# A routed decoder layer on one core: bias adds on GpSimd, token groups of 14 and 14 tiles, reordered ranks and exponential

### What does this kernel compute?

```python
x = x + proj_b                                           # self-attention, u = 1 block
n = layernorm(x)
q, k, v = n @ Wq.T + bq, ctx @ Wk.T + bk, ctx @ Wv.T + bv
x = x + softmax(q @ k.T / sqrt(128)) @ v                 # per batch, 64 x 64
h = layernorm(x)
rw = softmax(h @ router_w.T)                             # 32 experts
vals, idx = top_k(rw, 2)
for e in range(32):                                      # each token meets its two experts
    x = x + w_masked[:, e:e+1] * h @ expert_weights[e]
```

### What was edited?

GpSimd instead of VectorE adds `proj_b` to the token tiles of quads 1 to 7: four quads before its first scatter and three between scatters. The two groups have 14 tiles each, so the first has 15 pieces and the second 15 (before: 14 and 16). The ranks and row numbers of a quad are computed ahead of the residual of the attention, and the scatters of a tile wait for that tile's normalisation alone. The tables of the second group are made within the pipeline. ScalarE's exponential for the gates of the routed quads stands behind piece 18 instead of piece 23, and VectorE's copies 24 and 28 stand ahead of the two combinations that they followed. The last routed quad is combined and written tile by tile.

```diff
-GROUP_QUADS = [range(3), range(3, ROUTED)]
-GROUP_TILES = [range(quads[0] * TQ, (quads[-1] + 1) * TQ) for quads in GROUP_QUADS]
+GROUP_TILES = [range(14), range(14, ROUTED * TQ)]
+GROUP_END = [(ts[-1] // TQ) for ts in GROUP_TILES]
...
+            def add_proj_bias(q):                                    # gpsimd
+                pool.wait_ge(x_in[load_of(X_LOADS, q)], 16)
+                pool.tensor_tensor(xres[:, tiles(q), :], xres[:, tiles(q), :],
+                                   projb_t.unsqueeze(1).to_broadcast([P, TQ, D]), ALU.add).then_inc(x1_done, 1)
+            for q in range(1, NQ - 3):
+                add_proj_bias(q)
             for q in range(ROUTED):
+                if q in (1, 2, 3):
+                    add_proj_bias(q + NQ - 4)
...
+            for j in range(TQ):
+                t = (ROUTED - 1) * TQ + j
                 for k in range(TOPK):
+                    pool.indirect_dma_start(yg[:, t, k, :], None, yrows[1],
+                                            bass.IndirectOffsetOnAxis(ap=yidx[:, t, k:k + 1], axis=0)
+                                            ).then_inc(yg_last[j][k], 16)
...
-                if n == GROUP_START[1] + 9:                          # scalar
+                if n == 18:
                     act.wait_ge(lin_done, 2)
                     act.activation(lexp[:, 0:ROUTED * TQ, :], lexp[:, 0:ROUTED * TQ, :], ACT.Exp).then_inc(lexp_done, 1)
...
-                if a is not None:                                    # vector, in a step
-                    add_proj_bias(a)
-                    last = norm_stats(a, 0)
+                if d is not None and d < ROUTED:
+                    dve.wait_ge(rank_ps, d + 1)
+                    dve.tensor_tensor(pick[:, :, :, :], hot[:, tiles(d), :, :],
...
+                    dve.tensor_copy(ridx[:, tiles(d), :], row_all[:, tiles(d), :]).then_inc(ridx_done, 1)
...
+                if d == GROUP_END[1]:
+                    chunk_ends(1)
+                    chunk_tables(1)
...
             gate_sums(1, slice(0, ROUTED * TQ))                      # vector, behind the steps
+            dve_copy(24)
             dve.wait_ge(gate_done, 2)
             combine(0)
-            dve_copy(24)
             dve_copy(26)
+            dve_copy(28)
             combine(1)
-            dve_copy(28)
...
-            for q in range(5, ROUTED):
-                combine(q)
+            combine(5)
+            for j in range(TQ):
+                t = (ROUTED - 1) * TQ + j
+                for k in range(TOPK):
+                    dve.wait_ge(yg_last[j][k], 16)
...
+                    dve.scalar_tensor_tensor(xres[:, t, :], yg[:, t, k, :], gate[:, t, k:k + 1], xres[:, t, :],
+                                             ALU.mult, ALU.add).then_inc(last_done if k else last_half_done, 1)
```

More of the change, by code:

```diff
@@ L281, in decoder_layer @@
         half_done, res_done = sem("half_done"), sem("res_done")
+        last_half_done, last_done = sem("last_half_done"), sem("last_done")
+        yg_last = [[sem(f"yg_last{j}_{k}") for k in range(TOPK)] for j in range(TQ)]
         xn_last_ps, xn_last_done, w_two_done, w_last_done = (
@@ L347, in wait_copied @@
         def wait_copied(eng, n):
[L349 to L352, removed]
+            if by_vector(n):
+                eng.wait_ge(xcT_dve_done, sum(by_vector(m) for m in range(n + 1)))
             else:
-                eng.wait_ge(xcT_act_done, (n - FRONT_PIECES) // 2 + 1)
+                eng.wait_ge(xcT_act_done, sum(not by_vector(m) for m in range(n + 1)))
         def t_bank(n):
@@ L425, in _ @@
                     load(n)
-            for q in [*range(4), NQ - 1, *range(4, ROUTED)]:
+            for q in [*range(4), NQ - 1, *range(4, ROUTED - 1)]:
                 if q < ROUTED:
@@ L477, in _ @@
                                                 xn[:, t, :], None).then_inc(scat[g], 16)
[L478 to L483, removed]
+            for g in range(NGRP):
+                pool.wait_ge(yidx_done, g + 1)
+                for s in range(RING):
+                    pool.wait_ge(y_out[s], stores_of(s, GROUP_PIECES[g][-1] + 1))
+                for q in range(ROUTED - 1):
+                    for k in range(TOPK):
+                        for t in range(q * TQ, (q + 1) * TQ):
+                            if t in GROUP_TILES[g]:
+                                pool.indirect_dma_start(yg[:, t, k, :], None, yrows[g],
+                                                        bass.IndirectOffsetOnAxis(ap=yidx[:, t, k:k + 1], axis=0)
+                                                        ).then_inc(yg_in[q][k], 16)
+            for j in range(TQ):
+                t = (ROUTED - 1) * TQ + j
                 for k in range(TOPK):
[L485 to L488, removed]
+                    pool.indirect_dma_start(yg[:, t, k, :], None, yrows[1],
+                                            bass.IndirectOffsetOnAxis(ap=yidx[:, t, k:k + 1], axis=0)
+                                            ).then_inc(yg_last[j][k], 16)
         @block.scalar
@@ L533, in act_copy @@
                 act.wait_ge(xcT_ps, n + 1)
-                act.wait_ge(y_ps, n - 3)
+                wait(act, y_ps, n - 3)
                 act.activation(xcT[n % 4][:, :], t_bank(n)[:, :], ACT.Copy).then_inc(xcT_act_done, 1)
@@ L562, in _ @@
                         t = d * TQ + j
-                        last = act.activation(xn[:, t, :], xres[:, t, :], ACT.Identity,
-                                              bias=nmr[:, j:j + 1], scale=rstd[:, 1, i * TQ + j:i * TQ + j + 1])
-                    last.then_inc(xn_done, 1)
+                        act.activation(xn[:, t, :], xres[:, t, :], ACT.Identity, bias=nmr[:, j:j + 1],
+                                       scale=rstd[:, 1, i * TQ + j:i * TQ + j + 1]).then_inc(xn_done, 1)
+                if i == NQ:
+                    put(0)
+                    put(1)
                 if i == NQ + 1:
@@ L582, in _ @@
                     act.activation(xnT[:, :], pN[:, :], ACT.Copy).then_inc(xnT_done, 1)
+                if b is not None:
+                    act.wait_ge(logit_ps, b + 1)
+                    act.activation(logit[:, tiles(b), :], lg_ps, ACT.Copy).then_inc(logit_done, 1)
                 if p is not None:
@@ L588, in _ @@
                     norm_root(i + 1)
-                if b is not None:
-                    act.wait_ge(logit_ps, b + 1)
-                    act.activation(logit[:, tiles(b), :], lg_ps, ACT.Copy).then_inc(logit_done, 1)
+                if i == NQ:
+                    put(2)
             def scale_dense(e):
@@ L601, in scale_dense @@
                 last.then_inc(dense_scaled, 1)
-            for n in range(5, ALL_PIECES):
+            for n in range(FRONT_PIECES + 1, ALL_PIECES):
+                if n == GROUP_START[1]:
+                    act_copy(n + (n + 1) % 2)
                 if n % 2 == 1 and n + 2 in GROUP_PIECES[where(n)[0]]:
                     act_copy(n + 2)
-                if n == GROUP_START[1]:
-                    act_copy(n + 1)
                 put(n)
-                if n == 7:
+                if n == 6:
                     act.wait_ge(lin_done, 1)
                     act.activation(lexp[:, tiles(ROUTED), :], lexp[:, tiles(ROUTED), :], ACT.Exp).then_inc(lexp_done, 1)
-                if n == 12:
+                if n == 10:
                     act.wait_ge(xn_last_ps, 1)
                     act.activation(xnT[:, :], pR[:, :], ACT.Copy).then_inc(xn_last_done, 1)
-                if n == GROUP_START[1] + 9:
+                if n == 18:
                     act.wait_ge(lin_done, 2)
@@ L732, in chunk_places @@
                 dve.tensor_copy(yidx[:, gt, :], yidx_f[:, 0:gn, :]).then_inc(yidx_done, 1)
[L734 to L737, removed]
             def norm_stats(q, w):
-                dve.wait_ge(x2_done if w else x1_done, q + 1)
+                if w:
+                    dve.wait_ge(x2_done, q + 1)
+                elif q:
+                    dve.wait_ge(x1_done, q)
+                else:
+                    dve.wait_ge(x1_first, 1)
                 for j in range(TQ):
@@ L811, in dve_copy @@
                 dve.wait_ge(xcT_ps, n + 1)
-                if n >= 4:
-                    dve.wait_ge(y_ps, n - 3)
+                wait(dve, y_ps, n - 3)
                 dve.tensor_copy(xcT[n % 4][:, :], t_bank(n)[:, :]).then_inc(xcT_dve_done, 1)
-            add_proj_bias(0)
+            dve.wait_ge(x_in[load_of(X_LOADS, 0)], 16)
+            dve.tensor_tensor(xres[:, tiles(0), :], xres[:, tiles(0), :],
+                              projb_t.unsqueeze(1).to_broadcast([P, TQ, D]), ALU.add).then_inc(x1_first, 1)
             norm_stats(0, 0).then_inc(stat_done, 1)
@@ L845, in _ @@
                     dve_copy(4)
+                if d == GROUP_END[0] + 1:
+                    table_to_sbuf(0)
                 if norm_round(i):
@@ L882, in _ @@
                     dve.wait_ge(rstd_done, i + 1)
-                    wait(dve, xn_done, d)
```

(119 more changed lines are left out.)

68 lines of the change are left out of this document (29 added, 39 removed).

### What did one profiled run look like?

The page is one execution under the profiler, slowest core; times in us unless marked ns, Lnnn a source line. Parts: engine busy times, 40 slices in busy tenths (PEclk is TensorE's granted clock), DMA queues, the critical chain, the costliest instruction groups (busy, mean ns, idle before and its releaser), DMA issues.

```text
span 201.8 us, 4127 instructions
## 1 busy us (share of the span) xinstructions
PE 142.6 (71%) x1218; PEld 122.7 (61%) x1218; DVE 146.6 (73%) x648; ACT 103.9 (52%) x260; POOL 113.7 (56%) x134
## 2 busy tenths in 40 slices
PE   0897897877848978959891968815998969957000
PEld 0476665665727767858791867715898868957000
DVE  0987999999997979837657692049139999999820
ACT  2376878787835786456662253440546444534000
POOL 7000017777777777777700677777307777777710
PEclk9999999999995899999999699985999999978855
DMA  5699999931114774747678799983731323211530
GB/s 178 186 296 360 386 402 378 398 147 55 52 52 134 224 209 116 251 158 210 258 240 274 211 277 279 349 281 106 247 156 46 104 52 104 55 51 51 164 111 1
DMA packets 25062, 38.37 MB, mean 190 GB/s; under 512 B 3888, under 2 KB 11344, under 8 KB 25040
## 3 DMA queue, kind: packets, MB, share of 16 engines
q1 hardware_dynamic: 16800, 22.55, 34.6%
q0 software_dynamic: 3584, 7.35, 12.3%
q10 hardware_dynamic: 4656, 8.21, 11.0%
HBM read 20.27 MB, written 17.83 MB: 189 GB/s over the span
## 4 chain that ended last, share of the span: by engine, by line
DVE 27%; PE 20%; POOL 15%; issue 10%; ACT 9%; DMA 9%; SPq 4%; ACTq 2%; POOLq 1%; DVEq 0%
POOL yg L486 15%; DMA xc<-xrows 5%; DVE stats L743 4%; DVE xres L905 3%; SPq L419 3%; ACT yc L526 3%; PE pPT L1041 3%; PE pV L1041 2%; PE pO L1079 2%; DMA pack_a<-in_pack_a 2%; PE pXQ L998 2%; PE pN L1041 2%; DVE idx L853 2%; PE pPT L998 2%; DVE xres L805 2%
## 5 line engine op out<-in xcount | busy, mean ns | idle before, releaser
L475 POOL DMA_INDIRECT xrows<-xn,ridx x56 | 54.2, 967 | 41.7 <-DVE ridx L922 25.5
L486 POOL DMA_INDIRECT yg<-yrows,yidx x56 | 55.8, 996 | 36.1 <-DMA yrows<-yc 19.6
L805 DVE SCALAR_TENSOR_TENSOR xres<-yg,gate,xres 128x128 f32<-128x128 f32 x56 | 15.8, 346 | 3.7 <-DMA yg<-yrows,yidx 3.0
L1041 PE MATMUL pV<-W_all,xcT 128*128 128x128 f32 (+1 forms) x80 | 11.8, 294 | 7.3 <-DVE xcT L814 6.6
L1041 PEld LDWEIGHTS pV<-W_all,xcT 128*128 128x128 f32 x80 | 10.5, 205 | 7.9 <-DVE xcT L814 6.8
L563 ACT ACTIVATE xn<-xres,nmr,rstd 128x128 f32<-128x128 f32 x32 | 13.2, 482 | 2.0 <-DVE nmr L884 1.5
L743 DVE BATCH_NORM_STATS2 stats<-xres 128x6 f32<-128x128 f32 x64 | 13.9, 279 | 0.3
L1041 PE MATMUL pPT<-W_all,xcT 128*128 128x128 f32 (+1 forms) x88 | 12.4, 285 | 1.9 <-issue 1.0
L794 DVE TENSOR_TENSOR xres<-xres,scaled_y 128x512 f32<-128x512 f32 x16 | 11.1, 693 | 2.3 <-ACT scaled_y L599 1.0
L1041 PEld LDWEIGHTS pPT<-W_all,xcT 128*128 128x128 f32 x88 | 11.1, 197 | 2.7 <-issue 2.6
L1079 PE MATMUL pO<-v,probT 128*128 128x129 f32 x48 | 8.2, 310 | 4.8 <-ACT probT L552 4.8
(11 more groups left out here) (182 smaller groups left out, 382.2 us busy)
## 6 DMA issues: line engine op xcount, KB each, us to landing
yrows<-yc ACTq DMA_DIRECT2D x30, 256.0 KB, 2.8
xrows<-zeros SPq DMA_DIRECT2D x2, 2048.0 KB, 19.7
xc<-xrows SPq DMA_DIRECT2D x16, 256.0 KB, 3.5
xc<-xrows SPq DMA_DIRECT2D x56, 64.0 KB
out<-xres SPq DMA_DIRECT2D x8, 256.0 KB, 2.6
xrows<-xn,ridx POOLq DMA_INDIRECT x56
yg<-yrows,yidx POOLq DMA_INDIRECT x56, 2.7
ctxT<-in_ctx_T SPq DMA_DIRECT2D x3, 256.0 KB, 3.7
```

What stands on the lines that cost most here:

```text
L475: pool.indirect_dma_start(xrows[g], bass.IndirectOffsetOnAxis(ap=ridx[:, t, k:k + 1], axis=0), xn[:, t, :], None).then_inc(scat[g], 16)
L486: pool.indirect_dma_start(yg[:, t, k, :], None, yrows[g], bass.IndirectOffsetOnAxis(ap=yidx[:, t, k:k + 1], axis=0)).then_inc(yg_in[q][k], 16)
L805: last = dve.scalar_tensor_tensor(xres[:, t, :], yg[:, t, k, :], gate[:, t, k:k + 1], xres[:, t, :], ALU.mult, ALU.add)
L1041: last = pe.matmul(y_bank(n)[:, j * D:(j + 1) * D], xcT[n % 4][:, j * P:(j + 1) * P], W_all[:, ds(cols[j], D)], start=True, stop=True)
```

### How long did it take before?

| | before |
|---|---|
| median of 3 runs | 204.37 us (203.96 to 204.99) |
| profiled execution, its own time | 203.49 us |
| its span in the trace | 201.8 us |
| mean granted TensorE clock | 0.919 |
| DVE busy | 146.6 us (73%) |
| PE busy | 142.6 us (71%) |
| POOL busy | 113.7 us (56%) |
| ACT busy | 103.9 us (52%) |

### What was predicted before the run?

GpSimd's gathers were taken to set the end. From 204.4 us, 5.2 for fewer gathers, 1 for the tail and 5 for the second group's earlier start were subtracted, giving 193.2; predicted 193 us, range 188 to 199.

### Faster or slower?

New time over old: 1.016, so slower.

| | before | after |
|---|---|---|
| median of 17 runs each | 204.37 us | 207.94 us (206.01 to 210.9) |
| ratio | | 1.016, 95% interval 1.0129 to 1.0191 |
| profiled execution, its own time | 203.49 us | 207.94 us |
| its span | 201.8 us | 206.2 us |
| mean granted TensorE clock | 0.919 | 0.891 |

The change made the kernel slower by 1.6%, where 193 us were forecast.

A forecast was written before the change was run, and what follows sets the result against it.

The forecast's parts named there:

- The bound: GpSimd sets the end: the second group's gathers run from 151.14 to 191.36 us, then a tail of about 10 us.
- so the first gather starts near 110.5: GpSimd's first gather, at 112.18 us before, starts near 110.5, and the second group's near 146, 5 us sooner.
- pure gain of 4 us: In the front, where VectorE is the bound, bias adds taken off it give 0.61 us a quad, about 4 in all.
- less what the tables moved into it cost: Deduction, without a figure, from the front's gain of about 4 us, for the tables moved into the front.
- scatters start some 2 us earlier: GpSimd's scatters start some 2 us earlier but carry three bias adds among them, so are no gain.
- Fewer: 4 x 1.30 = 5.2 us less: Fewer gathers behind the second group's start, 28 instead of 32 at 1.30 us each, bring the end 5.2 us forward.
- to land 8 us sooner: The second group's stores could land 8 us sooner through the exponential at piece 18, earlier copies and one piece less.
- The extra piece: One more piece in the first group, ahead of the first gather, costs 1.3 us at 1.33 us a piece.
- row at 96.89 us: Profile row read as the products of piece 4, from which the first gather follows at 1.33 us a piece.
- 28 x 1.25: GpSimd must first end the first group's 28 gathers, 1.25 us each, 35.2 us, before the second group's start.
- The tail: About 10 us behind the last gather; combining and writing the last quad by tiles takes perhaps 1 us off.
- The way to slower: GpSimd's adds take several us each and slow VectorE; scatters and both groups start 12 us later, about 206 us; chance 0.06.

### Why was the prediction wrong?

**The bound was named rightly.** The forecast said that GpSimd's gathers set the end and that it would have no gap once begun. In the changed kernel its 56 gathers run from 123.88 to 195.81 us without one, and the end of the span is 10.4 us behind the last. From first to last it had 70.6 us (110.5 to 146, and 27 x 1.30 more), and it was 71.9, against 79.2 before.

**The step that failed is the start of the first gather**, "so the first gather starts near 110.5". It started at 123.88, 13.4 us later, and that alone turns 193 into over 206. The forecast took VectorE's adds of `proj_b`, 0.61 us a quad, off the front of ten pipeline steps as a pure gain of 4 us, of which its sum leaves some 1 us for the tables moved into the steps, and put nothing for stalls or waits. The steps became 10 us longer instead: the first group's piece 4, whose product comes at the end of the steps, was copied by ScalarE at 104.43 us and not at 94.46.

**The main cause of the measured outcome is that the ten pipeline steps grew by 10 us.** That made the first gather 11.7 us late, of which the closed gap gave back 7.25. With the adds back on VectorE, the old order in each step, and counts and tables in their old places, all together, the steps regained their pace (ScalarE's first instruction of quad 7 started at 70.54 us, against 79.18 in the changed kernel and 70.88 before; piece 4 was copied at 95.42) and the kernel took 200.15 us, ratio 0.9804 instead of 1.016. The three parts by themselves:

- Counts and tables in the steps, the only part whose effect alone is clear of the intervals: put back alone, 204.42 us, ratio 1.0025 (0.9979 to 1.007), against 1.016 (1.0129 to 1.0191). VectorE waited 1.66 and 1.90 us for counts, a TensorE product that stands behind the residual's transposition. The second group's tables, 2.5 us from 97.67 to 100.13, came to lie ahead of the last step. The forecast has this as "less what the tables moved into it cost", some 1 us, and no wait.
- Order: with ranks, selection and statistics in the old order alone, 206.56 us, ratio 1.0072 (1.0007 to 1.0137), which just overlaps. The forecast let the scatters start some 2 us earlier for it and saw no price. In the kernel before, VectorE's work of some 3 us between the one-hot rows and the selection (23.76 to 26.81 us in one step: add, statistics, residual) had covered TensorE's ranks; with the selection ahead of it, VectorE waited 0.35 to 0.75 us for them in every step, 2.6 us in the five until 80 us. With the old order back this fell to 0.2, but VectorE's waits for the attention's product in the same stretch rose from 4.0 to 6.4. The scatters started at 29.54, not earlier than 29.49.
- Adds: with the seven adds back on VectorE alone, 206.75 us, ratio 1.0117 (1.0034 to 1.02), not apart from 1.016. Taking 0.69 us seven times off VectorE is 4.8 us, and five of its instructions beside GpSimd's adds of 1.27 us lost 5.4 us: the pure gain of the forecast was none.

The three single gains by ratio, 2.8 + 1.8 + 0.9 = 5.5 us, are less than the 7.3 us of all three. With intervals of up to one per cent neither that difference nor how much each part has in the 10 us is settled; that the three together make them is.

**"Fewer: 4 x 1.30 = 5.2 us less" was no term of its own.** The forecast subtracts it because the second group has 28 gathers instead of 32. With GpSimd busy from the first gather to the last, the end is the first gather's start plus 72 us, however the tiles are divided. With the adds, order, counts and tables put back, first to last was 72.03 us with groups of 14 and 14 and 72.07 with groups of 12 and 16, and the second took 198.08 us, not more than the 200.15 of the first. The early exponential and the even groups are two ways to close the same gap of 7.88 us: with even groups and the exponential and the copies in their old places, VectorE waited 9.7 us for it again, the gap was 0.64 us and the kernel took 198.44 us. The second group's stores, which were to land 8 us sooner, did not set its start: its last product was copied at 147.09 us (147.70 before), and GpSimd had the first group's gathers until 160.

**The extra piece** was put at 1.3 us. In the changed kernel ten products instead of nine from piece 4 to the group's last took 13.9 us instead of 12.0, so it cost 1.9. The forecast's row at 96.89 us was taken for piece 4 and is piece 7; the two errors this makes, in the start and in the time for the stores to land (5.7 us from ScalarE's last copy to the first gather, not 3), cancel in the forecast. Its 28 x 1.25 is 35.0 and not 35.2; the first group's 28 gathers took 36.3 (123.88 to 160.21).

**The tail** was to be 1 us shorter with tiles written singly. It was 10.44 us before and 10.39 after: no gain.

**The way to slower** that the forecast named, adds that slow VectorE beside them and start everything 12 us later, met the size (11.7 us) and nearly the time (206 against 207.94). It was given 6%. That agreement is luck in good part: the adds took 1.27 us each, not several, and putting them back alone brought the first gather forward by 1.48 of the 11.7 us, which is less than the 2.1 us by which it differed between two kernels that were equal up to it. The rest came back only with counts, tables and order as well.

### What carries over to other kernels?

Work taken off a busy engine counts only if what stays does not wait in its place: before instructions are reordered, note for each what another engine does meanwhile, for the work in between may be its cover. Place a cross-engine read where its producer has long issued, not behind the very result that feeds the producer. Where one engine runs without a gap to the end, sum its whole run from its first start and move that start; two measures against the same gap are worth one. Undo the parts of a change alone and together: of three here, one alone was clear of noise, and all three were worth 7.3 us.

### What did the runs show of the hardware?

- GpSimd's float32 add of 128 x 512 took 1.27 us and VectorE's 0.69. Five VectorE instructions that met one of its adds were held until it ended, even a copy of 1 x 128 (1.29 us instead of 0.18). Statistics beside an add were not (1.63 us for eight tiles, with it and without). The Trainium skill, "SBUF — State Buffer", section "Who interferes with whom", says that the two engines share a port pair that is locked for a whole instruction, and that VectorE instructions with two inputs in SBUF, and copies and tensor_scalar in their two-port modes, can be blocked. The five held here are of these kinds (two with two inputs, a copy, two tensor_scalar), so the trace agrees. With the old order in each step some of the holds fell on other instructions, up to 1.99 us for one.
- An indirect DMA of one tile cost GpSimd 0.96 us for most scatters and 0.94 for most gathers (mean 1.00, single ones up to 1.82), with 0.30 between two: the 56 gathers took 72 us from first to last in three kernels with first starts at 113.93, 116.45 and 123.88 us.
- TensorE's granted clock fell at a wait of TensorE for VectorE. In the changed kernel TensorE waited 3.9 us, until 66.4, for a result of VectorE that stands behind the first group's tables; the granted clock was 0.94 over 64 to 66 us and 0.50, the lower level of 1.2 GHz, from 66 to 76. In the kernel before it was 0.50 from 60 to 66 us, behind 56 to 60 us in which TensorE was busy for 1.7. The first six matmuls of the attention's product took 1.61 us in this stretch (at 70.21, changed) and 1.66 in that one (at 62.34, before), and 0.94 or less in the steps at full clock. What the longer stretch adds to the steps by itself was not isolated.
